# Loading the 16-bit ids two slabs ahead in a one-core DLRM tower

### What does this kernel compute?

```python
e = jnp.stack([tbl_f[ids[:, f]] for f in range(26)], axis=1)          # 2048 x 26 x 128
combined = jnp.concatenate([dense_features[:, None, :], e], axis=1)   # 27 features
interactions = jnp.einsum('bfd,bgd->bfg', combined, combined)
z = jnp.concatenate([dense_features, interactions[:, iu, ju]], axis=1)   # pairs above the diagonal
h = jnp.concatenate([z, dense_features], axis=1)
h = jnp.maximum(h @ W_top1 + b_top1, 0.0)
h = jnp.maximum(h @ W_top2 + b_top2, 0.0)
y = h @ W_top3
```

### Which lines change?

Before the slab loop SyncE also loads the ids of slab 1. In slab n it loads the ids of slab n + 2 in place of slab n + 1, ahead of the dense load of slab n + 1 and the bounce of slab n as before; there is one buffer, so each part still waits until ScalarE has converted that part of slab n + 1.

```diff
             def slab_steps(slab):
                 if not is_last(slab):
-                    for part in range(len(ID_PARTS)):
-                        load_hot_ids(later(slab, 1), part)
+                    if not is_last(later(slab, 1)):
+
+                        for part in range(len(ID_PARTS)):
+                            load_hot_ids(later(slab, 2), part)
                     load_dense(later(slab, 1))
                 bounce(slab)
...
             sp.dma_start(columns[:, :], unit_columns).then_inc(columns_loaded, 16)
+            for part in range(len(ID_PARTS)):
+                load_hot_ids(later(FIRST, 1), part)
             for n in range(SLABS):
                 slab_steps((0, n))
```

### Where does the old version spend its time?

How to read it: one execution, slowest core, us unless ns; L and a number is a source line. 1 busy time by engine, 2 the same in 40 slices (tenths; PEclk the granted TensorE clock), 3 DMA queues, 4 the chain that set the end, 5 groups by cost and what they waited for, 6 DMA issues and landing times.

```text
span 407.4 us, 8750 instructions
## 1 busy us (share of the span) xinstructions
PE 360.4 (88%) x3088; PEld 355.4 (87%) x3088; DVE 191.9 (47%) x518; ACT 162.2 (40%) x300; POOL 274.0 (67%) x279
## 2 busy tenths in 40 slices
PE   0665989879996999979999899979999799999997
PEld 0664979879996999969998899969999799999887
DVE  1387635734336542637417443457407444373143
ACT  1353474046422455126441464235441364225522
POOL 4777778777777777777777577776777577772000
PEclk9969799989999899989999899999999899999999
DMA  6998122631254112542236112441135212430230
GB/s 189 227 261 261 47 67 64 161 89 49 66 121 146 52 52 64 130 132 51 64 79 176 45 52 67 119 145 39 52 80 148 90 45 69 114 94 19 37 72 1
DMA packets 46977, 39.04 MB, mean 96 GB/s; under 512 B 33462, under 2 KB 39854, under 8 KB 46962
## 3 DMA queue, kind: packets, MB, share of 16 engines
q1 hardware_dynamic: 37642, 18.95, 18.1%
q0 software_dynamic: 8704, 17.84, 16.7%
q10 hardware_dynamic: 616, 2.05, 2.0%
HBM read 33.06 MB, written 5.76 MB: 95 GB/s over the span
## 4 chain that ended last, share of the span: by engine, by line
PE 64%; DMA 15%; SPq 14%; ACT 3%; issue 2%; DVE 1%; ACTq 0%; DVEq 0%
PE gram L701 24%; PE lookup L666 19%; DMA hot_ids<-ids 8%; DMA pair_products<-stage 7%; PE lookup L682 6%; SPq L288 5%; PE mlp L725 4%; PE mlp L726 4%; PE mlp L727 4%; SPq L314 4%; SPq L337 3%; ACT emb L279 1%; ACT stage L451 1%; DMA inter<-pair_products 1%; ACT emb L443 1%
## 5 line engine op out<-in xcount | busy, mean ns | idle before, releaser
L387 POOL DMA_INDIRECT rows<-tbl,idx x272 | 273.2, 1005 | 94.4 <-issue 81.1
L666 PE MATMUL lookup<-hot,table_high 125*128 125x256 f32 x576 | 154.7, 304 | 18.0 <-DVE table_low L547 13.7
L542 DVE TENSOR_SCALAR hot<-hot_rows 128x512 fp32r<-128x512 f16 (+1 forms) x320 | 108.3, 405 | 125.3 <-PE lookup L666 115.9
L666 PE MATMUL lookup<-hot,table_low 125*128 125x256 f32 x576 | 151.1, 298 | 0.0
L666 PEld LDWEIGHTS lookup<-hot,table_high 125*128 125x128 f32 x576 | 120.0, 208 | 19.5 <-issue 13.7
L666 PEld LDWEIGHTS lookup<-hot,table_low 125*128 125x128 f32 x576 | 119.8, 208 | 0.0
L701 PE MATMUL gram<-emb 128*108 128x104 f32 x1024 | 100.0, 258 | 1.8 <-ACT emb L279 0.8
L701 PEld LDWEIGHTS gram<-emb 128*108 128x108 f32 x1024 | 98.8, 175 | 2.3 <-issue 2.3
L451 ACT COPY stage<-gram 108x416 f32<-108x416 f32 x128 | 64.7, 505 | 35.1 <-PE gram L701 34.3
L682 PE MATMUL lookup<-ident,rows 128*128 128x128 f32 x272 | 39.3, 280 | 23.7 <-ACT emb L279 23.7
L276 ACT COPY emb<-lookup 128x512 f32<-128x512 f32 (+1 forms) x40 | 21.7, 543 | 93.9 <-PE lookup L666 93.9
(11 more groups left out here) (73 smaller groups left out, 272.5 us busy)
## 6 DMA issues: line engine op xcount, KB each, us to landing
pair_products<-stage SPq DMA_DIRECT2D x28, 175.5 KB
rows<-tbl,idx POOLq DMA_INDIRECT x272, 2.6
raw<-tbl SPq DMA_DIRECT2D x5, 448.0 KB
hot_ids<-ids SPq DMA_DIRECT2D x8, 256.0 KB, 4.1
inter<-pair_products SPq DMA_DIRECT2D x16, 117.0 KB
raw<-tbl ACTq DMA_DIRECT2D x4, 448.0 KB
hot_ids<-ids SPq DMA_DIRECT2D x8, 192.0 KB, 4.2
hot_ids<-ids SPq DMA_DIRECT2D x8, 128.0 KB, 3.7
```

What stands on the lines that cost most here:

```text
L387: nc.gpsimd.indirect_dma_start(rows[h][:, n * EMBED:(n + 1) * EMBED], None, tables[f], bass.IndirectOffsetOnAxis(idx[:, tile, f:f + 1], ax ...
L542: nc.vector.tensor_scalar(hot[:, k, 0:n, :], hot_rows[:, first:first + n, :], float(k), None, ALU.is_equal).then_inc(hot_made, 1)
L666: last = nc.tensor.matmul(lookup[fill % LOOKUP_BANKS][:, n * SLAB:(n + 1) * SLAB], part[t][:, k * EMBED:(k + 1) * EMBED], hot[0:ROW_PARTS, ...
```

### How fast was the old version?

| what | before |
|---|---|
| median of 3 runs (lowest to highest) | 411.72 us (408.08 to 413.25) |
| profiled execution's own time / its span | 409.35 / 407.4 us |
| TensorE busy | 360.4 us (88%) |
| VectorE / ScalarE / GpSimd busy | 191.9 (47%) / 162.2 (40%) / 274.0 us (67%) |
| ScalarE idle until `hot_ids` landed, before L435 | 37.8 us, 7 times |
| TensorE idle before the transposes L682, ended by ScalarE's emptied bank | 23.7 us, 8 times |
| SyncE waiting at L297 for VectorE's `dense_low` | 159.2 us, 7 times |
| share of the chain that ended last: TensorE / DMA / SyncE's queue | 64% / 15% / 14% |

### What was predicted before the run?

TensorE's wait for ids bounded the gain at 17 us, with GpSimd's gathers the next limit; 1.5 us from slabs 1 and 2 together plus 2.9 from each of 3 to 6 gave 13: 411.7 - 13 = 398.7 us, range 393 to 406.

### What happened to the run time?

The edit saved 3.5% of the run time.

| | before | after |
|---|---|---|
| median (lowest to highest), runs taken side by side | 409.9 us (407.32 to 413.25) | 395.4 us (394.79 to 397.01) |
| ratio, with its 95% interval | | 0.9648 (0.9561 to 0.9735): faster |
| profiled execution / its span | 409.35 / 407.4 us | 395.19 / 393.2 us |
| TensorE busy | 360.4 us (88%) | 356.1 us (91%) |
| GpSimd busy | 274.0 us (67%) | 273.5 us (70%) |

Ratios compare fast executions alone; of the 13 executions of the kernel before that the experiments are compared with, three, at 414.13 us and above, were slow.

What follows compares the result with a forecast made beforehand.

Steps and rivals of the forecast that it cites:

- The wait goes in slabs 1 to 6, at most 17 us: TensorE's 2.74 us idle between transposes, behind ScalarE's stop for ids, vanishes in slabs 1 to 6: at most 17 us.
- SyncE's new waits hold nothing up: SyncE's added waits are for conversions ScalarE does before the first self products, well ahead of the bounce: no cost.
- A slab of TensorE would shrink to 44.6 us: Without the wait for ids, a TensorE slab of 47.50 us would become 44.6 us.
- The gathers hold slabs 1 and 2 to 1.5 us together: GpSimd, still catching up with 38 and 37 gathers a stretch, leaves slabs 1 and 2 about 1.5 us saved together.
- Slabs 3 to 6 give 2.9 us each: Each of slabs 3 to 6 saves 2.9 us.
- GpSimd's gathers are the next limit: 34 gathers at 0.95 + 0.30 us take 43 us or a little more, against a 44.6 us TensorE slab.
- The way to slower, gathers lengthened by the id traffic: Id traffic beside 272 gathers adds 0.08 us each: 22 us on against 13 saved, near 421 us; slower 0.03.

### Why was the prediction right?

The main cause, outright: ScalarE takes its work in program order, and it stood up to 6.9 us a slab for ids that had left SyncE's queue only behind the previous slab's bounce (its self products stored to DRAM and loaded back), with TensorE's next bank still full behind that stop. This is shown without the change: with the id loads left late and only ScalarE's first conversion moved behind the fourth one-hot bank, the kernel took 396.65 us (ratio 0.966), the change itself 395.4 us (0.965).

The direction, the wait and the time (398.7 us forecast, 395.4 measured) were right, but 13 us forecast and 14.2 between the two profiled spans agree in part by luck, because two terms that were off nearly cancel: slabs 1 and 2 gave 8.1 us more than forecast, and the last slab took 7.0 us that the sum had left out.

- *The wait goes in slabs 1 to 6, at most 17 us.* Right: TensorE's idle time before these transposes was 3.8, 3.1, 2.7, 2.3, 2.7 and 2.4 us, 17.0 in all. Idle time of all kinds in these six slabs fell from 17.0 to 1.9 us. That slab 0 has no such wait was wrong: TensorE stood 5.2 us there in the same way before the change, and 6.7 us after it.
- *SyncE's new waits hold nothing up.* Right: SyncE waited 64.2 us in all for ScalarE's conversions, and yet stood 90.0 us more, just ahead of the stores, for ScalarE to fill `stage` with the products (77.2 before), so the stores did not leave late.
- *A slab of TensorE would shrink to 44.6 us.* Too long: it became 42.8 and 42.9 where no rows were short, because the granted clock had been left out. Five of the six waits were followed by a fall of the granted clock to 0.50, its lower level (1.2 of 2.4 GHz); after the change no slab from 1 to 6 shows one, and busy time in them fell by 6.1 us for the same work. With the wait kept and TensorE given 20 spare products in it, the kernel before ran at 402.49 us instead of 411.05: 8.6 us between the medians (5.5 to 11 by the ratio's interval), 5.6 us between the profiled executions, for holding the clock up. The Trainium skill (TensorE: Matmul & The Clock Gate, section "HAM oscillation — how this bites in real kernels") says that a wait of TensorE can make the work behind it start at half rate, and counts that apart from the wait; this trace agrees, with 43.2 us busy in the slab whose clock held against 44.5 to 44.6 in those of slabs 2 to 4 and 6.
- *The gathers hold slabs 1 and 2 to 1.5 us together.* This step failed. Those two gained 9.6 us, with no wait for rows at all. With 1003 ns for a gather on average and 0.30 us between two, GpSimd got through 33 of them in each of these slabs, where 34 are needed. It fell behind by only about one gather a slab, so rows gathered ahead lasted for a while, and the shortage showed first in slabs 4 to 6, as some 44 us in place of 42.9.
- *Slabs 3 to 6 give 2.9 us each.* Their 11.6 us agree with the measured sum (4.0, 2.7, 2.1, 2.8), but as the wait and the clock less what the gathers took, so the agreement is luck.
- *GpSimd's gathers are the next limit.* Right as a mechanism, and its place was missed: the last slab, which the sum left alone, lost 7.0 us. There TensorE comes for the last tile while 5 of its 17 gathers are still out, waits 4.41 us, and does the self products at the fallen clock in 8.62 instead of 6.30 us. With 4 of 17 gathers of each tile left out the changed kernel took 383.65 us and its last stretch 44.8 us instead of 52.0; the kernel before with the same gathers left out took 409.31, hardly less than 411.05. Between these two the change was worth 25.7 us. The last slab is also the one that asks for its second tile's rows sooner, about 28 us in where slab 6 started on its last nine blocks at about 32; how much of the 7.0 us comes from that order was not tried.
- *The way to slower, gathers lengthened by the id traffic.* It did not come: a gather took 1003 ns on average after and 1005 before.

### What carries over to other kernels?

Before a load is blamed for a wait, look at what stands behind its consumer on an engine that works in order; moving the consumer from behind the second one-hot bank to behind the fourth was worth as much here (396.65 us) as loading a slab earlier (395.4 us). A wait of TensorE is to be priced with the slower work behind it (here 15.1 us of idle time and 6.1 of busy time went together), and a rate that just suffices before must be carried through to the last tile, which may ask for its rows sooner than the tiles before it did. A queue's share of busy time does not show that it is full: GpSimd is "70% busy" over the span after the change, with 0.94 us of work and 0.30 us of "issue" in every 1.25 us. The Trainium skill (Perfetto Trace Analysis, section "What 'DMA-bound' means") counts as one way of being DMA-bound that the issuing engine's sequencer track is solid DMA slices, a time in which descriptors are made and not data moved. This trace agrees but for the gaps: in the last stretch GpSimd's only idle time between gathers was those 0.30 us, and the DMA engines were 31% busy.

### What did the runs show of the hardware?

The clock did not follow the length of the wait alone: before the change a wait of 2.3 us in slab 4 was followed by a fall (0.96 over the slab), one of 2.7 us in slab 5 was not (1.00). With 4 of 17 gathers of each tile left out, the kernel before shows the same split at other slabs: a wait of 2.2 us in slab 2 was followed by a fall, one of 2.3 us in slab 3 was not. Columns of these two stretches: length, busy us (operations) of PE, PEld, DVE, ACT and POOL, granted clock, DMA share, GB/s.

```profile
117.60:164.40 46.80, 44.63 (x388) 44.15 (x388) 21.84 (x63) 18.77 (x36) 25.70 (x27) 0.96 0.29 75
164.40:209.80 45.40, 43.07 (x387) 42.58 (x388) 21.83 (x63) 18.77 (x36) 25.62 (x27) 1.00 0.29 77
```

Busy time differs by 1.56 us for the same work. What decides it was not tried.
